# Attention with a gated expert layer on one core: the two score products put side by side, and the third weight matrix's low part moved from GpSimd to VectorE

## The chip, the cores and the metric

One core of one Trainium2 chip runs the whole program. The metric is device time in microseconds, the median of repeated runs. Five engines run their own instruction lists in order and meet through semaphores: TensorE (PE in the profile, its weight loads PEld), VectorE (DVE), ScalarE (ACT), GpSimd (POOL) and SyncE (SP), which issues most DMAs.

## The reference

The input has 32 rows of 256 tokens of width 256. Every row goes through cross attention with 16 heads over its own 256 context tokens, then every token through a shared gated layer and the two best of eight experts.

```python
def attention(memory, query, b, seq_len):
    Q = _split_heads(query, 16) * dh ** (-0.5)
    logits = einsum('bhqd,bhkd->bhqk', Q, Kh) + b
    logits = logits + MASK_VALUE * (1.0 - valid)[:, None, None, :]
    return einsum('bhqk,bhkd->bhqd', softmax(logits), Vh)

def ffn(x, ...):
    shared = (silu(x @ sw1) * (x @ sw2)) @ sw3
    w, idx = top_k(softmax(x @ rw + rb), 2)
    gates = sum(w / sum(w) * one_hot(idx, 8))
    routed = einsum('betd,bte->btd', (silu(x @ ew1) * (x @ ew2)) @ ew3, gates)
    return shared + routed

x = x + attention(ctx, layernorm(x), b, n)
x = x + ffn(layernorm(x), ...)
```

## The kernel before, in words

The kernel has two phases. Nothing is reordered by a scheduler: each engine's list is the order in which its Python block writes the instructions, and the same `iteration` or `tile` is written once for every engine.

**Attention phase** (to about 965 us of the span). One call of `iteration(i, p)` for row b = 2i + p. It finishes the scores of row b, starts those of row b + 1, ends the attention of row b - 1 and runs the shared layer of row b - 2. p is 0 for even rows and 1 for odd ones; rows 6 to 27 are a loop over pairs, the others are written out. On TensorE an iteration has eight steps (`step(s, turns, after)`, L979). In a step stand:

- `scores_t` (L915, matmul at L922): transposed scores of row b for one pair of heads into `st_ps`; ScalarE takes the exponential of them (L846) and so frees `st_ps` for the next step;
- `scores` (L900, matmul at L910): plain scores, two steps behind, into `s_ps`, which VectorE reduces to a row maximum in two halves (`maximum`, L653, L659). In steps 0 and 1 they are the last two of row b, in steps 2 to 7 the first six of row b + 1. A half of `s_ps` is written only when the maximum of the same half before it is done (semaphore `max_done`, L908);
- `weigh` (L927, matmul at L936) in even steps: probabilities times values;
- `turns`: transposes. Step 2 has `turn_o` (L1030), the finished attention output, on which VectorE's reciprocal waits (L714); step 4 has `turns4`, step 5 `turns5` (both L896), step 6 `turn_xn` (L1076), the normalised row, which ScalarE copies for the router;
- `after`: more transposes, the shared layer's `ff_up` (L951, in steps 0, 1, 3, 4; each waits for VectorE's `fh` of the slice before, L683), `ff_down` (L964, steps 6 and 7) and the router (L1091).

VectorE's own list in an iteration is long: six maxima of row b + 1 and two of row b, both layer norms, the gated unit of four slices (L680, L683), and in even rows five parts of the routing tables as well (`place`).

**Expert phase** (from about 965 us). 45 tiles: 30 of 512 tokens, then 15 half tiles of 256 (n = 30 to 44). Each float32 matmul is made of three terms with a rounded high part and a low part of each operand, so each weight matrix is split: ScalarE writes the high part (`w_part`, L1433), and the low part is the difference of two arrays in SBUF. Tile n splits the weights of tile n + 1. In full tiles VectorE writes all three low parts (L1508). In half tiles VectorE writes the first two, and GpSimd the third (`w3_part`, L1288, the subtraction at L1292), between its scatter-adds of the finished rows (L1311) and its copies of the next rows' gates and indices (L1298, L1304). A half tile has four slices `hc`. For each, TensorE makes gate and up (L1369), ScalarE the SiLU (L1453), VectorE the product `h_full` (L1516), ScalarE its high part `h_hi` (L1459), VectorE its low part `h_lo` (L1520). Gate and up of slice hc wait for `h_full` of slice hc - 2. After slice 0 TensorE does the down product (L1389) of the tile before, then transposes the next rows (`turn`, L1352). SyncE loads the weights of a later tile into `w_raw` once all three low parts of the buffer's old content are written.

Of the kernel before, what the change touches and what calls it, by code (L numbers as in the profile page):

```python
# [24 lines left out]
F32 = mybir.dt.float32  # L25
# [44 lines left out]
def hold(eng, passed, ready, value):  # L70

    if not isinstance(value, int) or value > 0:
        eng.wait_ge(ready, value)
        eng.sem_inc(passed, 1)
# [223 lines left out]
def attention_phase(nc, sh, rt, x, ctx, itok, att_b, rw, rb, out, xn_dram, slots_dram, ident, first_rows, first_w, first_split):  # L298
# [7 lines left out]
    HALF = S * 2  # L306
# [6 lines left out]
    U = PAIRS  # L313
# [3 lines left out]
    w_hi, w_lo, w_hi_ready, w_lo_ready, w3_lo_ready = first_split  # L317
# [6 lines left out]
    with ExitStack() as st:  # L324
# [95 lines left out]
        part = lambda t, n: t[:, :, :, n * DH:(n + 1) * DH]  # L420
# [467 lines left out]
        def _(pe):  # L888
# [26 lines left out]
            def scores_t(b, p, u):  # L915
                pe.wait_ge(qm_rows_ready, QB * b + u // 2 + 1)
                for kt in range(J):
                    for hh in range(2):
                        if kt == 0:
                            wait_for(pe, exp_done, 2 * (U * b + u) - 1 + hh)  # L920
                        c0 = (hh * J + kt) * S
                        last = t.matmul(st_ps[:, c0:c0 + S], k_rows[p][half[hh], u, kt * P:kt * P + P],  # L922
                                        qm_rows[half[hh], u, :], start=True, stop=True)
                        if kt == J - 1:
                            last.then_inc(st_done, 1)
# [43 lines left out]
            def iteration(i, p, prev=True, cur=True, nxt=True, nxt2=True, nxt3=True, pair=True, old=True,  # L969
                          zero=True, feed=True, ffn=True, fin=True):  # L970
                b = 2 * i + p
                q = 1 - p
# [6 lines left out]
                def step(s, turns=(), after=()):  # L979


                    if cur:
                        scores_t(b, p, s)
                    wb, wp, wg = (b - 1, q, G - 1) if s == 0 else (b, p, s // 2 - 1)
                    weighs = s % 2 == 0 and (prev if s == 0 else cur)
                    for f in turns:
                        f()
                    if weighs:
                        weigh(wb, wp, wg)
                    if s < 2 and cur:  # L990
                        scores(b, p, U - 2 + s)
                    elif s >= 2 and nxt:
                        scores(b + 1, q, s - 2)
                    for f in after:
                        f()

# [141 lines left out]
def expert_phase(nc, sh, rt, xn_dram, slots_dram, shared_w, routed_w, out, ident, rows0, w_raw0,  # L1138
# [8 lines left out]
    LAST = N // 2  # L1147
    W1, W2, W3 = 0, DC * HID, 2 * DC * HID
    PART = DC * HID
# [9 lines left out]
    with ExitStack() as st:  # L1159
# [120 lines left out]
        @block.gpsimd  # L1280
        def _(pool):
            g = nc.gpsimd
            g.iota(run_i[:], pattern=[[1, 1]], base=0, channel_multiplier=1).then_inc(run_ready, 1)
            for row in range(sh.B - 4, sh.B):
                rt.scatter(pool, row // 2, row % 2, slots_dram[0:sh.SPARE0, :])
            for p in range(2):
                pool.wait_ge(rt.scattered[p], 16 * ROW_T * sh.B)
            def w3_part(i, p):  # L1288
                n = 2 * i + p
                hold(pool, passed, w_hi_ready, 3 * n + 3)  # L1290
                cols = slice(2 * PART, 3 * PART)
                g.tensor_tensor(w_lo[p][:, cols], w_raw[p][:, cols], w_hi[p][:, cols].bitcast(F32), ALU.subtract)\  # L1292
                    .then_inc(w3_lo_ready, 1)

            def take_meta(i, p, w):

                hold(pool, passed, rows_ld[p], 16 * i + 16)
                g.tensor_copy(meta[p][:, 0:w // P, :], rows[p][:, 0:w // P, D:D + 2]).then_inc(meta_ready, 1)  # L1298

            def add(i, p, w, landed):  # L1300

                n, m = 2 * i + p, w // P // 2
                hold(pool, passed, meta_ready, n + 1)
                g.tensor_copy(idx[p][:, 0:2 * m], meta[p][:, 0:2 * m, 1]).then_inc(idx_ready, 1)  # L1304
                hold(pool, passed, added, landed)
                for k in range(2):
                    hold(pool, passed, y_ready, 2 * n + k + 1)
                    if k == 0:
                        hold(pool, passed, idx_ready, n + 1)
                    for c in range(m * k, m * k + m):  # L1310
                        g.indirect_dma_start(out, bass.IndirectOffsetOnAxis(ap=idx[p][:, c:c + 1], axis=0),  # L1311
                                             y_out[p][:, c, :], None, compute_op=ALU.add).then_inc(added, 16)

            def tile(i, p, part, w_before=T, w3=False, w_after=T):

                before, after = ((i - 1, 1), (i, 1)) if p == 0 else ((i, 0), (i + 1, 0))
                add(*before, w_before, added_by(2 * i + p - 1, part))
                if w3:
                    w3_part(*after)
                if w_after:  # L1320
                    take_meta(*after, w_after)

            take_meta(0, 0, T)
            take_meta(0, 1, T)
            tile(0, 1, 0)
            with pool.Fori(1, SINGLE // 2 - 1) as i:
                tile(i, 0, 0)
                tile(i, 1, 0)
            tile(SINGLE // 2 - 1, 0, 0)
            tile(SINGLE // 2 - 1, 1, 0, w_after=HALF)  # L1330
            tile(SINGLE // 2, 0, 0, T, True, HALF)
            with pool.Fori(SINGLE // 2, LAST - 1) as i:
                tile(i, 1, 1, HALF, True, HALF)
                tile(i + 1, 0, 1, HALF, True, HALF)
            tile(LAST - 1, 1, 1, HALF, True, HALF)
            tile(LAST, 0, 1, HALF, w_after=None)
            add(LAST, 0, HALF, added_by(N - 1, 1))
            pool.wait_ge(added, added_by(N, 1))
# [152 lines left out]
        def _(dve):  # L1491
# [19 lines left out]
            def tile(i, p, w=T, w_before=T, w_after=T, final=False, between=()):  # L1511
                n = 2 * i + p
                after = (i, 1) if p == 0 else (i + 1, 0)
                for hc in range(HC):
                    dve.wait_ge(silu_done, HC * n + hc + 1)
                    v.tensor_tensor(h_full[hc % 2][:, 0:w], act_g[hc % 2][:, 0:w], up[:, hc % 2, 0:w], ALU.mult).then_inc(h_done, 1)  # L1516
                    if w == T and hc > 0:
                        w_part(*after, hc - 1)
                    dve.wait_ge(h_hi_ready, HC * n + hc + 1)
                    v.tensor_tensor(h_lo[p][:, hc, 0:w], h_full[hc % 2][:, 0:w], h_hi[p][:, hc, 0:w].bitcast(F32), ALU.subtract)\  # L1520
                        .then_inc(h_lo_ready, 1)
                    if w == HALF and hc == 0 and not final:
                        for k in range(2):
                            w_part(*after, k)
                    if hc == 0 and not final:
                        x_part(*after, w_after)
                    if 0 < hc <= len(between):
                        between[hc - 1]()
# [137 lines left out]
```

## Time and profile before

| | |
|---|---|
| median of 3 runs | 1736.39 us (1735.51 to 1738.57) |
| the profiled execution's own time | 1738.21 us |
| its span | 1736.0 us |
| PE busy | 1585.1 us, 91% of the span |
| DVE busy | 1262.4 us, 73% |
| ACT busy | 973.9 us, 56% |
| POOL busy | 929.9 us, 54% |
| mean granted TensorE clock | 0.965 |

The span is one execution; its own time has what lies around the span too (2.2 us). Busy shares are means over two phases with different limits, so the prediction reads the two phases apart.

### The profile page before, as it was taken

What the parts mean: (1) busy time and instruction counts of PE and PEld (TensorE: products, weight loads), DVE (VectorE), ACT (ScalarE), POOL (GpSimd) and SP (SyncE); (2) the same over time, 40 slices, a digit from 0 to 9 for tenths busy, and PEclk for the clock granted to TensorE, in tenths of its full rate; (3) what the DMA queues carried; (4) which work ended last, traced back from release to release, by engine and by line L of the source; (5) the groups of instructions that cost most, each with busy time, mean ns of one, the idle gap of its engine ahead of it and who ended that gap; (6) DMA issues with size and microseconds to landing.
All of it is one profiled execution on the core that took longest, in us unless ns stands there. A gap on an engine that the chain in (4) does not pass through costs nothing. (4 is left out here: it accounts for less than half of the span.)

```text
span 1736.0 us, 40722 instructions
## 1 busy us (share of the span) xinstructions
PE 1585.1 (91%) x12580; PEld 1321.8 (76%) x12580; DVE 1262.4 (73%) x2911; ACT 973.9 (56%) x1814; POOL 929.9 (54%) x1352
## 2 busy tenths in 40 slices
PE   5999999999999999999999479999999999988886
PEld 3677777777777777777776368888989898888776
DVE  6888888888888888888887465656565555567764
ACT  3765555555555555555556145656555555555553
POOL 6455676666667666666764354444443434354444
PEclk9999999999999999999999689999999999999888
DMA  6323233232323324233323466666666666666662
GB/s 211 113 74 112 98 113 101 90 128 79 122 96 110 102 89 130 79 122 96 110 92 117 139 184 163 139 161 142 160 139 161 140 160 137 143 159 163 171 163 26
DMA packets 164489, 218.56 MB, mean 126 GB/s; under 512 B 12492, under 2 KB 123596, under 8 KB 164428
## 3 DMA queue, kind: packets, MB, share of 16 engines
q1 hardware_dynamic: 136684, 181.20, 32.5%
q0 software_dynamic: 27744, 36.59, 13.0%
q8 instruction: 33, 0.54, 0.1%
q14 instruction: 28, 0.23, 0.0%
HBM read 141.09 MB, written 76.66 MB: 125 GB/s over the span
## 5 line engine op out<-in xcount | busy, mean ns | idle before, releaser
L1311 POOL DMA_INDIRECT out_rows<-y_out,idx x150 | 236.1, 1574 | 405.1 <-ACT y_out L1444 356.4
L659 DVE TENSOR_REDUCE negm<-s_ps 128x2 f32<-128x512 f32 x512 | 328.3, 682 | 22.8 <-PE s_ps L910 20.1
L846 ACT ACTIVATE prob<-st_ps 128x512 f32<-128x512 f32 x512 | 279.9, 603 | 38.8 <-PE st_ps L922 32.4
L1389 PE MATMUL y<-w_hi,h_hi 128*128 128x256 f32 x600 | 175.4, 292 | 13.2 <-DVE h_lo L1520 13.2
L1520 DVE TENSOR_TENSOR h_lo<-h_full,h_hi 128x512 fp32r<-128x512 f32 (+1 forms) x180 | 148.0, 822 | 53.2 <-ACT h_hi L1459 53.2
L858 ACT CAST k_rows<-tp 128x512 fp32r<-128x512 f32 x128 | 75.4, 589 | 190.6 <-PE tp L896 190.6
L1389 PE MATMUL y<-w_lo,h_hi 128*128 128x256 f32 x600 | 174.0, 290 | 0.0
L1389 PE MATMUL y<-w_hi,h_lo 128*128 128x256 f32 x600 | 173.7, 290 | 0.0
L1453 ACT ACTIVATE act_g<-gate 128x512 f32<-128x512 f32 (+1 forms) x180 | 94.9, 527 | 130.5 <-PE up L1369 130.2
L951 PE MATMUL ff<-fx_hi,w_hi 128*128 128x256 f32 x448 | 139.8, 312 | 28.2 <-DVE fh L683 28.1
L1508 DVE TENSOR_TENSOR w_lo<-w_raw,w_hi 128x1024 fp32r<-128x1024 f32 x118 | 143.3, 1224 | 29.4 <-ACT w_hi L1433 29.4
L910 PE MATMUL s_ps<-k_rows,q_rows 64*128 64x256 f32 x1024 | 141.2, 327 | 23.6 <-DVE negm L659 20.6
L1369 PE MATMUL gate<-x_hi,w_hi 128*128 128x512 f32 (+1 forms) x360 | 135.3, 376 | 29.7 <-DVE h_full L1516 23.6
L294 POOL DMA_INDIRECT slot_rows<-stages,idx_s x128 | 129.8, 1014 | 56.3 <-issue 28.9
L910 PEld LDWEIGHTS s_ps<-k_rows,q_rows 64*128 64x128 f32 x1024 | 86.9, 189 | 93.9 <-issue 55.2
L1502 DVE TENSOR_TENSOR x_lo<-tp_e,x_hi 128x1024 fp32r<-128x1024 f32 (+1 forms) x45 | 47.1, 1046 | 153.1 <-ACT x_hi L1428 152.8
L1459 ACT CAST h_hi<-h_full 128x512 fp32r<-128x512 f32 (+1 forms) x180 | 98.8, 549 | 96.5 <-DVE h_full L1516 96.5
L1516 DVE TENSOR_TENSOR h_full<-act_g,up 128x512 f32<-128x512 f32 (+1 forms) x180 | 107.4, 597 | 56.7 <-ACT act_g L1453 56.2
L936 PE MATMUL pv<-prob,v_and_one 128*32 128x256 f32 x2048 | 139.8, 391 | 1.2 <-ACT prob L846 1.2
L922 PE MATMUL st_ps<-qm_rows,k_rows 64*128 64x256 f32 x1024 | 135.7, 334 | 3.4 <-ACT prob L846 3.4
L1433 ACT CAST w_hi<-w_raw 128x1024 fp32r<-128x1024 f32 x132 | 136.2, 1042 | 0.7 <-DMA w_raw<-in_L_ffn_ew 0.7
L1389 PEld LDWEIGHTS y<-w_hi,h_hi 128*128 128x128 f32 x600 | 119.6, 199 | 16.8 <-DVE h_lo L1520 15.6
(212 smaller groups left out, 4469.9 us busy)
## 6 DMA issues: line engine op xcount, KB each, us to landing
w_raw<-in_L_ffn_ew SPq DMA_DIRECT2D x129, 512.0 KB, 4.8
slot_rows<-zeros SPq DMA_DIRECT2D x43, 516.0 KB, 9.5
stages<-xn_rows SPq DMA_DIRECT2D x64, 258.0 KB, 5.1
c_in<-in_ctx SPq DMA_DIRECT2D x32, 512.0 KB, 4.3
rows<-slot_rows SPq DMA_DIRECT2D x28, 516.0 KB, 4.3
xn_rows<-xn SPq DMA_DIRECT2D x32, 258.0 KB, 2.7
x_in<-in_x SPq DMA_DIRECT2D x32, 256.0 KB, 4.5
x_res<-in_x SPq DMA_DIRECT2D x32, 256.0 KB, 2.8
```

The lines of the kernel that those rows point to most:

```text
L659: v.tensor_reduce(negm[:, j, mine], s_ps[:, a * HALF:(a + 1) * HALF].rearrange("p (h s) -> p h s", h=2), AX.X, ALU.max, negate=True).then_ ...
L846: a.activation(prob[:, s % 4, cols], st_ps[:, cols], ACT.Exp).then_inc(exp_done, 1)
L910: last = t.matmul(s_ps[:, c0:c0 + S], q_rows[half[hh], pair, j * P:j * P + P], k_rows[p][half[hh], pair, :], start=True, stop=True)
L922: last = t.matmul(st_ps[:, c0:c0 + S], k_rows[p][half[hh], u, kt * P:kt * P + P], qm_rows[half[hh], u, :], start=True, stop=True)
L936: last = t.matmul(pv[OW * r:OW * (r + 1), g % 2, :], v_cols[p][:, kt, h, :], prob[:, u % 4, c0:c0 + S], start=(kt == 0), stop=(kt == J - 1))
L951: last = t.matmul(ff[:, n, :], a[:, at:at + P], x_part[:, c, :], start=(k == 0), stop=(k == 5))
L1311: g.indirect_dma_start(out, bass.IndirectOffsetOnAxis(ap=idx[p][:, c:c + 1], axis=0), y_out[p][:, c, :], None, compute_op=ALU.add).then_in ...
L1369: last = t.matmul(bank[:, hc % 2, 0:w], a[:, at:at + P], b[:, c, 0:w], start=(k == 0), stop=(k == 3 * DC - 1))
L1389: last = t.matmul(y[:, k, c * D:(c + 1) * D], a[:, hc, tok:tok + P], b[:, at:at + D], start=(m == 0), stop=(m == 3 * HC - 1))
L1433: a.copy(w_hi[p][:, cols], w_raw[p][:, cols]).then_inc(w_hi_ready, 1)
L1508: v.tensor_tensor(w_lo[p][:, cols], w_raw[p][:, cols], w_hi[p][:, cols].bitcast(F32), ALU.subtract)\
L1520: v.tensor_tensor(h_lo[p][:, hc, 0:w], h_full[hc % 2][:, 0:w], h_hi[p][:, hc, 0:w].bitcast(F32), ALU.subtract)\
```

## The change

In each attention step `scores` stands right behind `scores_t`, ahead of the step's `turns` and of `weigh`. In half tiles VectorE writes the third low part, behind its third `h_lo`, and GpSimd no longer does.

```diff
@@ TensorE, attention, step(s, turns, after)
                     if cur:
                         scores_t(b, p, s)
+                    if s < 2 and cur:
+                        scores(b, p, U - 2 + s)
+                    elif s >= 2 and nxt:
+                        scores(b + 1, q, s - 2)
                     wb, wp, wg = (b - 1, q, G - 1) if s == 0 else (b, p, s // 2 - 1)
                     weighs = s % 2 == 0 and (prev if s == 0 else cur)
                     for f in turns:
                         f()
                     if weighs:
                         weigh(wb, wp, wg)
-                    if s < 2 and cur:
-                        scores(b, p, U - 2 + s)
-                    elif s >= 2 and nxt:
-                        scores(b + 1, q, s - 2)
                     for f in after:
                         f()
@@ GpSimd, expert phase
-            def w3_part(i, p):
-                n = 2 * i + p
-                hold(pool, passed, w_hi_ready, 3 * n + 3)
-                cols = slice(2 * PART, 3 * PART)
-                g.tensor_tensor(w_lo[p][:, cols], w_raw[p][:, cols], w_hi[p][:, cols].bitcast(F32), ALU.subtract)\
-                    .then_inc(w3_lo_ready, 1)
@@ GpSimd, tile(i, p, part, ...)
                 add(*before, w_before, added_by(2 * i + p - 1, part))
-                if w3:
-                    w3_part(*after)
                 if w_after:
                     take_meta(*after, w_after)
@@ VectorE, tile(i, p, ...), in the loop over hc
                     if w == HALF and hc == 0 and not final:
                         for k in range(2):
                             w_part(*after, k)
+                    if w == HALF and hc == 2 and not final:
+                        w_part(*after, 2)
```

On TensorE, steps 5 and 6 of an attention iteration before (an `ff_up` ahead of them, an `ff_down` behind):

```order
L922 MATMUL st_ps<-qm_rows,k_rows 128x256 x4
L896 MATMUL tp<-ident_r,q_tok 128x128 x8
L910 MATMUL s_ps<-k_rows,q_rows 128x256 x4
L922 MATMUL st_ps<-qm_rows,k_rows 128x256 x4
L1076 MATMUL tp<-ident,xn 128x128 x4
L936 MATMUL pv<-prob,v_and_one 32x256 x8
L910 MATMUL s_ps<-k_rows,q_rows 128x256 x4
L964 MATMUL ff<-w_hi,fh_hi 128x256
```

The same place with the change:

```order
L922 MATMUL st_ps<-qm_rows,k_rows 128x256 x4
L910 MATMUL s_ps<-k_rows,q_rows 128x256 x4
L896 MATMUL tp<-ident_r,q_tok 128x128 x8
L922 MATMUL st_ps<-qm_rows,k_rows 128x256 x4
L910 MATMUL s_ps<-k_rows,q_rows 128x256 x4
L1076 MATMUL tp<-ident,xn 128x128 x4
L936 MATMUL pv<-prob,v_and_one 32x256 x8
L964 MATMUL ff<-w_hi,fh_hi 128x256
```

In step 5 the plain scores moved ahead of eight transposes, in step 6 ahead of the transposes of the normalised row and of `weigh`, so that the two `scores` of steps 5 and 6 now have only the eight transposes and one `scores_t` between them.

On VectorE, the second half of a half tile with the change (line numbers of the changed kernel, nine less than before here; register work is left out):

```order
L1511 TENSOR_TENSOR h_lo<-h_full,h_hi 128x256
L1507 TENSOR_TENSOR h_full<-act_g,up 128x256
L1511 TENSOR_TENSOR h_lo<-h_full,h_hi 128x256
L1499 TENSOR_TENSOR w_lo<-w_raw,w_hi 128x1024
L1507 TENSOR_TENSOR h_full<-act_g,up 128x256
L1511 TENSOR_TENSOR h_lo<-h_full,h_hi 128x256
```

The fourth row is new; it stands ahead of the last slice's `h_full`. GpSimd's list of a half tile before, from which it came:

```order
L1304 CAST idx<-meta 128x2
L1311 DMA out_rows<-y_out,idx 8704x256
L1311 DMA out_rows<-y_out,idx 8704x256
L1292 TENSOR_TENSOR w_lo<-w_raw,w_hi 128x1024
L1298 COPY meta<-rows 128x4
```

With the change the fourth of these rows is gone, and the copy of the next rows' gates follows the two scatter-adds directly.

## Rows read from the trace of the kernel before

**Rows 1.** Windows: stretches, busy time and count of PE, PEld, DVE, ACT, POOL, clock, DMA.

```profile
200.00:800.00 600.00, 562.96 (x5310) 444.00 (x5308) 516.26 (x1459) 349.26 (x699) 390.14 (x682) 0.98 0.31 102
1560.00:1720.00 160.00, 131.48 (x947) 128.10 (x947) 109.35 (x134) 85.96 (x172) 72.88 (x61) 0.89 0.56 143
```

**Rows 2.** Waits, 200 to 800 us: who waited for whom, total, times, longest.

```profile
PE ff L951 <- DVE fh L683: 22.4, 23, 1.5
```

**Rows 3.** Timeline of PE, an even row, steps 2 and 3: start, length, instruction.

```profile
503.33 1.09 PE L1030 MATMUL tp<-ident,oT 128*128 128x128 f32 x8
...
508.40 0.90 PE L896 MATMUL tp<-ident_r,q_tok 128*128 128x128 f32 x8
```

**Rows 4.** Timeline of DVE, the same row.

```profile
504.02 0.26 DVE L714 RECIPROCAL rec<-tp 128x16 f32<-128x16 f32 x1 [0.98 <-PE tp L1030]
...
506.63 1.28 DVE L659 TENSOR_REDUCE negm<-s_ps 128x2 f32<-128x512 f32 x2
...
518.44 1.28 DVE L659 TENSOR_REDUCE negm<-s_ps 128x2 f32<-128x512 f32 x2
...
523.09 0.17 DVE L779 TENSOR_TENSOR logits<-tp,rb_sb 128x16 f32 x1 [0.90 <-PE tp L1091]
```

**Rows 5.** Timeline of PE, the same row, steps 6 and 7.

```profile
518.46 0.63 PE L1076 MATMUL tp<-ident,xn 128*128 128x128 f32 x4
...
520.01 0.50 PE L910 MATMUL s_ps<-k_rows,q_rows 64*128 64x256 f32 x4
520.45 0.39 PE L964 MATMUL ff<-w_hi,fh_hi 128*128 128x256 f32 x1
...
523.24 0.51 PE L922 MATMUL st_ps<-qm_rows,k_rows 64*128 64x256 f32 x4
...
523.99 0.89 PE L896 MATMUL tp<-ident_r,q_tok 128*128 128x128 f32 x8
```

**Rows 6.** Timelines of DVE, POOL and PE, the odd row before it.

```profile
476.98 1.47 DVE L731 TENSOR_TENSOR x<-att,x_res 128x512 f32<-128x512 f32 x1
...
486.83 1.29 DVE L659 TENSOR_REDUCE negm<-s_ps 128x2 f32<-128x512 f32 x2 [0.30 <-PE s_ps L910]
...
476.63 1.27 POOL L550 TENSOR_TENSOR k_tok<-c_in,k_tok 128x512 fp32r<-128x512 f32 x1
...
489.29 0.38 PE L964 MATMUL ff<-w_hi,fh_hi 128*128 128x256 f32 x1
```

**Rows 7.** Windows: two even rows just behind the waits of step 3.

```profile
508.50:512.50 4.00, 4.00 (x24) 3.71 (x24) 3.93 (x15) 1.46 (x3) 0.37 (x1) 0.58 0.21 66
387.00:391.00 4.00, 4.00 (x47) 3.29 (x44) 3.93 (x15) 2.53 (x6) 0.47 (x1) 1.00 0.25 66
```

**Rows 8.** Half tiles, by line: count, ns min/median/max, first and last start; last row busy, mean.

```profile
L1520 DVE TENSOR_TENSOR h_lo<-h_full,h_hi x63: 424/426/3574, 1525.7 to 1724.6; 128x256 fp32r<-128x256 f32 x60, 128x512 fp32r<-128x512 f32 x3
...
L1292 POOL TENSOR_TENSOR w_lo<-w_raw,w_hi x14: 2764/2927/2969, 1542.9 to 1709.4; 128x1024 fp32r<-128x1024 f32 x14
...
L1508 DVE TENSOR_TENSOR w_lo<-w_raw,w_hi 128x1024 fp32r<-128x1024 f32 x26 | 30.7, 1222 | 6.8 <-ACT w_hi L1433 6.8
```

**Rows 9.** Timeline of PE, half tiles: the transposes that end each tile's down product.

```profile
1536.65 0.60 PE L1352 MATMUL tp_e<-ident,rows 128*128 128x128 f32 x4
...
1600.32 0.60 PE L1352 MATMUL tp_e<-ident,rows 128*128 128x128 f32 x4
1611.27 0.60 PE L1352 MATMUL tp_e<-ident,rows 128*128 128x128 f32 x4
...
1705.47 0.60 PE L1352 MATMUL tp_e<-ident,rows 128*128 128x128 f32 x4
```

**Rows 10.** Timelines of DVE and POOL from 1600.32; chain of waits, one gate product.

```profile
1605.27 2.83 DVE L1520 TENSOR_TENSOR h_lo<-h_full,h_hi 128x256 fp32r<-128x256 f32 x1 [0.47 <-ACT h_hi L1459]
...
1604.84 2.97 POOL L1292 TENSOR_TENSOR w_lo<-w_raw,w_hi 128x1024 fp32r<-128x1024 f32 x1
...
1638.03 0.71 PE gate L1369 x6
```

More of the change, by code:

```diff
@@ L1312, in add, with tile @@
                                              y_out[p][:, c, :], None, compute_op=ALU.add).then_inc(added, 16)
-            def tile(i, p, part, w_before=T, w3=False, w_after=T):
+            def tile(i, p, part, w_before=T, w_after=T):
                 before, after = ((i - 1, 1), (i, 1)) if p == 0 else ((i, 0), (i + 1, 0))
                 add(*before, w_before, added_by(2 * i + p - 1, part))
-                if w3:
-                    w3_part(*after)
                 if w_after:
@@ L1330, in _ @@
             tile(SINGLE // 2 - 1, 1, 0, w_after=HALF)
-            tile(SINGLE // 2, 0, 0, T, True, HALF)
+            tile(SINGLE // 2, 0, 0, T, HALF)
             with pool.Fori(SINGLE // 2, LAST - 1) as i:
-                tile(i, 1, 1, HALF, True, HALF)
-                tile(i + 1, 0, 1, HALF, True, HALF)
-            tile(LAST - 1, 1, 1, HALF, True, HALF)
+                tile(i, 1, 1, HALF, HALF)
+                tile(i + 1, 0, 1, HALF, HALF)
+            tile(LAST - 1, 1, 1, HALF, HALF)
             tile(LAST, 0, 1, HALF, w_after=None)
```

## The prediction

> **What bounds the kernel now.** I read the windows first, for the two places that the change touches. In the attention phase TensorE is busy 563 of 600 us at a clock of 0.98, with VectorE at 516 beside it; in the half tiles TensorE is busy only 131 of 160 us, at 0.89 [rows 1]. So attention is bound by TensorE with VectorE close behind, and half tiles by something else. Then the waits: what TensorE waits for in attention is VectorE, above all `fh` ahead of `ff_up` (22.4 us in 23 waits over 20 rows) [rows 2]. The timelines show where the two engines are tied. In step 2 VectorE stands idle until `turn_o` (0.98 us), then works without a gap up to the maxima of steps 3 to 6; at the end of step 6 it is idle again until the router (0.90 us) [rows 4]. So from `turn_o` to `ff_up` of step 4 VectorE sets the pace, and from there round to the next `turn_o` TensorE does. A delay of TensorE in step 6 is therefore paid in full, one of `turn_o` goes through VectorE. Last, the half tiles: there one `h_lo` in four lasts up to 3.57 us where the median is 0.43, and the 14 GpSimd subtractions of about 2.93 us are as many as the long ones [rows 8].
>
> **Half tiles.** *What goes.* The `h_lo` at 1605.27 took 2.83 us instead of 0.43, so 2.40 us too long [rows 8, 10], and what it has beside it is GpSimd's subtraction from 1604.84 on, which ends at 1607.8, 0.3 us ahead of it [rows 10]. With that gone I take the 2.40 us as gone: TensorE waits for `h_full`, which stands behind it on VectorE. *What comes.* VectorE does the subtraction itself for 1.22 us [rows 8], ahead of the last `h_full`. ScalarE's `h_hi` and the down product's last terms wait for that one, so I count 1.2 us on the path. GpSimd is late nowhere without it: its next copy only comes earlier. SyncE's next weight load waits for this low part: GpSimd ended it at 1607.8, VectorE would at 1605.27 + 0.43 + 1.22 = 1606.9, so no load starts later, and the DMA queues, busy 0.56 of the time [rows 1], have room for tiles a quarter shorter.
>
> *The period.* 13 tiles lie between the transposes at 1536.65 and 1705.47, 12.99 us each; where the long `h_lo` falls late in the tile the period is only 10.95 us (1600.32 to 1611.27) [rows 9], elsewhere it also stops gate and up. The short tile shows what is left when TensorE isn't stopped as well: 10.95 - 2.40 + 1.2 = 9.75 us. The gain is 13 x (12.99 - 9.75) = **42 us**; the fourteenth tile's share I leave as margin. Bounds: if the new place costs as much as the short tile's stall, the period stays 10.95, a gain of 26.5 us; on the other side TensorE's own work is the floor, twelve groups of six matmuls (eight for gate and up, four for down) of 0.71 us and the transposes of 0.60, 9.1 us [rows 9, 10], a gain of 50 us.
>
> A rule of the Trainium skill speaks against this part: Perfetto Trace Analysis (Optimizing Scalar/DVE Operations) says that a saturated VectorE may be relieved by handing work to GpSimd, and adds that the two share an SBUF port, so that it might not help. By its first half the change would add 14 x 1.22 = 17 us; the measured 2.40 us of blocking decides for the second half.
>
> **Attention, step 6.** The plain scores now need the maximum of step 5's scores before TensorE may go on to `turn_xn` and `weigh`; before, those two covered it. In an even row this maximum starts at 518.44 [rows 4]. How TensorE follows a maximum is seen in step 3: it started at 506.63, and the instruction behind the scores at 508.40, 1.77 us later [rows 3, 4]. So `turn_xn` starts at 518.44 + 1.77 = 520.21 instead of 518.46. From `turn_xn` over `weigh` it is 1.55 us (518.46 to 520.01), then `ff_down` follows directly, at 521.76 instead of 520.45 [rows 5]: **+1.31 us**. Queued behind the waiting scores are `turn_xn`, which ScalarE copies for the router, and `weigh`; the 1.5 us of `ff_down` still cover that copy. VectorE gives nothing back, as it waits for the router behind them. In an odd row the maximum itself waited 0.30 us for its scores, which now come earlier, so it starts at 486.53; `ff_down` then at 486.53 + 1.77 + 1.55 = 489.85 instead of 489.29 [rows 6]: **+0.56 us**.
>
> **Attention, step 2.** `turn_o` comes behind both products. The pair takes 0.75 us where it already stands together (523.24 to 523.99, step 7), one product alone 0.44 (520.01 to 520.45) [rows 5]: `turn_o` is 0.31 us later, VectorE's chain with it, and TensorE's `ff_up` of step 4 behind that: **+0.31** in even rows. In odd rows VectorE's add at 476.98 takes 1.47 us beside a GpSimd subtraction from 476.63 on [rows 6], whose end isn't moved; I take the delay as swallowed there (0, bound 0.31).
>
> **Steps 0, 4 and 5.** A pair saves 2 x 0.44 - 0.75 = 0.13 us of TensorE. In step 4 the wait for `fh` eats it, in step 5 the pair replaces one that was there across the step's end (scores of 5, `scores_t` of 6). In step 0 it counts where TensorE sets the pace into the next row, from even to odd rows: -0.13 in odd ones.
>
> **Sum of attention.** Even rows with the shared layer and routing: b = 4 to 28, 13 rows x (1.31 + 0.31) = 21 us. Odd rows b = 3 to 29, 14 x (0.56 - 0.13) = 6 us. The few others I leave at zero. 27 us, 31 with the upper bound.
>
> **The clock.** After the waits of step 3 the granted clock fell to 0.58 over four microseconds in some even rows, in others it stayed at 1.00 [rows 7]; so it was in 8 of the 12 even rows from 199 to 868 us, in none of the odd ones, whose wait in step 3 is shorter. Half speed is the 1.2 GHz level. Such a fall costs TensorE at most 0.42 x 4 = 1.7 us; rows that have one lack the wait for `fh` of up to 1.5 us [rows 2] in turn and are no longer, so it is hidden today, and I take 1.3 us. The new wait of step 6 stands before `turn_xn` and `weigh` in the same way, but nothing waits behind it, so a fall there is paid. I take one in half of the even rows: 6.5 x 1.3 = **8 us**; bounds 0 and 27 x 1.3 = 35.
>
> **Sum.** Against the profiled execution's own 1738.2 us: -42 + 27 + 8 = -7, so 1731. That execution lies 1.8 us over the median of the runs shown, so I forecast **1729** for the median.
>
> **The rivals.**
> *A, slower: the clock.* If the waits of step 6 drop the clock in nearly every row, attention costs 27 + 35 = 62 us, and the time is 1736 + 62 - 42 = 1756. It decides from (42 - 27) / 1.3 = 12 falls in the 27 rows on. For it: the wait in even rows is longer than that of step 3; against it: odd rows, whose wait is short, show no fall, nor do the waits for `fh`. Chance 0.14.
> *B, slower: VectorE's new work* eats what GpSimd's absence gives, period 10.95: 1736 - 26.5 + 35 = 1745. For it: it stands ahead of the `h_full` on which three engines meet. Chance 0.08. *B2*: the long `h_lo` isn't GpSimd's doing and stays: 1736 + 14 x 1.2 + 35 = 1788. Equal counts and the place beside each other speak against it. Chance 0.03.
> *C, no fall of the clock:* -42 + 27 = -15, 1721. Chance 0.25.
> *D, the pairs win:* if the maxima come early enough, only what a pair saves is left: 32 rows x 4 x 0.13 = 17 us less, and 1736 - 42 - 17 = 1677. Against it stands the start of the maximum at 518.44, behind VectorE's gated unit. Chance 0.06. The Trainium skill has the rule behind such a gain, TensorEngine Tiling (Array Packing), Tiling Modes: changing the tiling mode drains TensorE, and both products use the same 64-row mode. The 0.13 us agrees with it.
>
> **The numbers.** My forecast has 0.44 and by itself spans 1722 to 1740. Within 0.2% (3.5 us, about what measurements of this kernel tell apart) means 1733 to 1740. Faster: C, D and 0.30 of the forecast, 0.61. Same: 0.12 of the forecast and 0.02 of B, 0.14. Slower: the rest, 0.25. The range 1712 to 1748 leaves out D, B2 and the far half of A.
>
> **What would show it.** Right: every `h_lo` near 0.43 us, half tiles near 9.75 us apart; in step 6 a new wait of TensorE's `s_ps` for `negm`, over 1 us in even rows and about half that in odd ones; rows of the loop about 1.6 and 0.4 us longer than today; the attention phase ending 27 to 35 us later. Wrong: long `h_lo` without GpSimd beside them, or no wait in step 6, or a low clock behind step 6 in odd rows as well, or weights that land too late for a 10 us tile.

## The result and the profile after

| | before | after |
|---|---|---|
| median of the paired runs | 1737.48 us (1735.51 to 1742.36, 4 runs) | 1719.71 us (1718.49 to 1720.21, 4 runs) |
| span of the profiled execution | 1736.0 us | 1717.1 us |
| mean granted clock | 0.965 | 0.969 |

The ratio is 0.9893 (95% interval 0.9871 to 0.9915), 17.8 us faster. The forecast was 7.4 us faster (1729 against 1736.4): the sign and the range held, the size was less than half.

Line numbers of the expert phase are nine lower in the changed kernel. First the windows, over the stretches of [rows 1] (the second one is shorter, as half tiles end sooner):

```profile
200.00:800.00 600.00, 549.83 (x5133) 436.64 (x5131) 477.27 (x1423) 341.51 (x679) 378.95 (x658) 0.97 0.30 102
1560.00:1680.00 120.00, 115.73 (x945) 112.77 (x944) 86.48 (x145) 84.37 (x172) 53.24 (x50) 1.00 0.83 215
```

In the half tiles TensorE, busy 131 of 160 us before, is now busy 116 of 120 us, at a granted clock of 1.00 where it had 0.89. Two of the tile periods before show what that is: the short one of the prediction, and a long one.

```profile
1600.32:1611.27 10.95, 9.60 (x78) 9.19 (x77) 7.98 (x11) 6.31 (x15) 6.03 (x5) 1.00 0.51 113
1623.53:1637.43 13.90, 11.62 (x77) 11.42 (x77) 8.98 (x12) 7.25 (x16) 6.00 (x5) 0.81 0.75 213
```

The 11 long periods before had 0.81 to 0.93, the two short ones and all of the changed kernel 1.00. So in the long ones TensorE's own work took longer as well, in the one shown by 2 us for about as many matmuls. How much of a period's gain is the clock's and how much the shorter wait's is not told apart.

Attention went the other way: in the same 600 us TensorE gets through 5133 matmuls instead of 5310. But VectorE's busy time fell by more than its instructions did, from 516 to 477 us, 7.6% against 2.5% (1459 to 1423). The prediction had nothing of the kind.

**Half tiles.** The `h_lo` group (count, shortest, median and longest in ns), and the transposes that end a tile:

```profile
L1511 DVE TENSOR_TENSOR h_lo<-h_full,h_hi x70: 424/426/693, 1521.5 to 1705.6; 128x256 fp32r<-128x256 f32 x60, 128x512 fp32r<-128x512 f32 x10
```

```profile
1564.34 0.60 PE L1343 MATMUL tp_e<-ident,rows 128*128 128x128 f32 x4
...
1690.34 0.60 PE L1343 MATMUL tp_e<-ident,rows 128*128 128x128 f32 x4
```

The longest `h_lo` was 3.57 us [rows 8] and is 0.69 us now (a full tile's). From 1564.34 to 1690.34 lie 13 periods of 9.69 us; the forecast was 9.75. On VectorE the third low part stands where the diff put it, and costs what the others do:

```profile
1578.92 0.51 DVE L1511 TENSOR_TENSOR h_lo<-h_full,h_hi 128x256 fp32r<-128x256 f32 x1 [0.47 <-ACT h_hi L1450]
1579.35 1.21 DVE L1499 TENSOR_TENSOR w_lo<-w_raw,w_hi 128x1024 fp32r<-128x1024 f32 x1
1581.37 0.43 DVE L1511 TENSOR_TENSOR h_lo<-h_full,h_hi 128x256 fp32r<-128x256 f32 x1 [0.47 <-ACT h_hi L1450]
```

**Attention.** The waits of TensorE from 200 to 800 us (total, times, longest), the first row from the kernel before, the others with the change:

```profile
PE s_ps L910 <- DVE negm L659: 12.1, 30, 0.9
```

```profile
PE s_ps L910 <- DVE negm L659: 28.0, 54, 1.2
PE ff L951 <- DVE fh L683: 20.1, 26, 1.6
```

The wait for `fh` is about as it was [rows 2]. That for the maximum grew by 15.9 us. Of the 28.0 us, 7.6 in 16 waits stand in step 6 of even rows; the rest stands ahead of step 3's scores, which are earlier now too, up to 1.2 us in even rows and 0.51 + 0.22 in odd ones. The prediction has no term for step 3. The run `pair_not6` below keeps those waits, and its rows are within 0.1 us of what they were before the change. Steps 5 and 6 of an even row on TensorE (b = 14), then the maximum that it waits for:

```profile
471.61 0.70 PE L922 MATMUL st_ps<-qm_rows,k_rows 64*128 64x256 f32 x4
473.03 0.38 PE L910 MATMUL s_ps<-k_rows,q_rows 64*128 64x256 f32 x1 [0.72 <-DVE negm L659]
473.63 0.50 PE L910 MATMUL s_ps<-k_rows,q_rows 64*128 64x256 f32 x3 [0.21 <-DVE negm L659]
474.06 0.66 PE L1076 MATMUL tp<-ident,xn 128*128 128x128 f32 x4
...
```

```profile
472.29 1.28 DVE L659 TENSOR_REDUCE negm<-s_ps 128x2 f32<-128x512 f32 x2
```

From the start of the maximum to `turn_xn` it is 474.06 - 472.29 = 1.77 us, the very distance read from step 3 [rows 3, 4]. The next odd row has no such wait, and two other things are new in it:

```profile
491.61 1.27 POOL L550 TENSOR_TENSOR k_tok<-c_in,k_tok 128x512 fp32r<-128x512 f32 x1
...
492.93 0.68 DVE L731 TENSOR_TENSOR x<-att,x_res 128x512 f32<-128x512 f32 x1
...
500.57 0.40 PE L910 MATMUL s_ps<-k_rows,q_rows 64*128 64x256 f32 x4
500.90 0.88 PE L896 MATMUL tp<-ident_r,q_tok 128*128 128x128 f32 x8
501.70 0.70 PE L922 MATMUL st_ps<-qm_rows,k_rows 64*128 64x256 f32 x4
502.57 0.88 PE L910 MATMUL s_ps<-k_rows,q_rows 64*128 64x256 f32 x4 [0.17 <-issue]
```

VectorE's add at 492.93 takes 0.68 us, not 1.47 [rows 6]: GpSimd's subtraction ended at 492.88, just ahead of it. And the scores of step 5 stand ahead of the eight transposes: their maximum no longer waits for them, as it did by 0.30 us [rows 6], and starts 12.65 us behind `turn_o` (501.62 in a row from 488.97 on) instead of 13.81 (486.83 in one from 473.02 on). Step 6 has 0.17 us of idle time left. The grouped rows of that add for 200 to 800 us (busy time, mean ns), before and after:

```profile
L731 DVE TENSOR_TENSOR x<-att,x_res 128x512 f32<-128x512 f32 x20 | 24.4, 1218 | 0.0
```

```profile
L731 DVE TENSOR_TENSOR x<-att,x_res 128x512 f32<-128x512 f32 x19 | 15.2, 802 | 0.0
```

**The clock**, 2 us behind the start of `turn_xn` in two even rows (b = 16, b = 14):

```profile
538.10:542.10 4.00, 4.00 (x32) 3.55 (x26) 0.20 (x2) 0.00 (x0) 1.98 (x3) 0.73 0.00 0
476.06:480.06 4.00, 3.99 (x40) 3.71 (x40) 1.53 (x5) 1.52 (x4) 2.92 (x5) 1.00 0.00 0
```

In the first the granted clock is 0.73, part of the window at the 1.2 GHz level, and TensorE gets through 32 matmuls instead of 40. That row lasts 33.31 us, the other 31.77. Such a stretch is called a fall below. Behind step 6 four of the 13 even rows have one (b = 6, 10, 16, 22), and no odd row from b = 3 on. Falls behind step 3, which the kernel before had in 8 even rows, are still there. This is b = 12, from 5.2 us behind its `turn_o` on:

```profile
400.35:404.35 4.00, 4.00 (x25) 3.79 (x26) 3.93 (x15) 1.29 (x3) 0.42 (x1) 0.58 0.21 66
```

The row lasts 31.79 us, as long within 0.1 us as b = 14 and 26, which have no fall at all. Two rows at 0.50 in this place (b = 8 and 20) are 0.2 to 0.3 us longer. So behind step 3 a fall costs little or nothing, behind step 6 it costs 1.5 us. From b = 6 to 26 four even rows have it behind step 6, five behind step 3 (b = 8, 12, 18, 20, 24), and none has both.

**Where the time went**, in spans, with a row's length taken from one `turn_o` to the next:

| part | before | after | difference | forecast |
|---|---|---|---|---|
| 13 half-tile periods | 168.8 | 126.0 | -42.8 | -42 |
| last transposes to the end (the fourteenth tile) | 30.5 | 26.8 | -3.8 | 0 ("margin") |
| even rows b = 4 to 28 (13), falls included | 396.0 | 419.4 | +23.4 | +21 and +8 |
| odd rows b = 3 to 29 (14) | 419.7 | 422.1 | +2.4 | +6 |
| b = 1, 2 and 30 | 72.7 | 75.2 | +2.6 | 0 |
| ahead of `turn_o` of b = 1 | 59.3 | 58.5 | -0.8 | 0 |
| sum | | | -19 | -7 |

Of the odd rows' 2.4 us b = 3 alone has 2.2; its granted clock is 0.95, and that of b = 1 0.93, where both had 1.00 before. From b = 9 to b = 27 odd rows are 0.1 us shorter than they were.

### The profile page after: what moved, and what is told of

The parts are those of the page before. It is cut to its first block and busy times, and to the rows that moved or that the text cites. A ratio compares the mean times of both kernels' runs of the same rounds, so it can differ in the third digit from the quotient of the medians.

```text
span 1717.1 us, 40708 instructions
## 1 busy us (share of the span) xinstructions
PE 1572.3 (92%) x12580; PEld 1313.0 (76%) x12580; DVE 1206.7 (70%) x2925; ACT 976.2 (57%) x1814; POOL 906.3 (53%) x1338
## 5 line engine op out<-in xcount | busy, mean ns | idle before, releaser
L1499 DVE TENSOR_TENSOR w_lo<-w_raw,w_hi 128x1024 fp32r<-128x1024 f32 x132 | 160.5, 1225 | 29.0 <-ACT w_hi L1424 29.0
L1380 PE MATMUL y<-w_hi,h_hi 128*128 128x256 f32 x600 | 171.5, 286 | 9.6 <-DVE h_lo L1511 9.6
L1380 PE MATMUL y<-w_hi,h_lo 128*128 128x256 f32 x600 | 169.7, 283 | 0.0
L1380 PE MATMUL y<-w_lo,h_hi 128*128 128x256 f32 x600 | 169.7, 283 | 0.0
L294 POOL DMA_INDIRECT slot_rows<-stages,idx_s x128 | 129.3, 1010 | 56.4 <-issue 28.4
L910 PEld LDWEIGHTS s_ps<-k_rows,q_rows 64*128 64x128 f32 x1024 | 95.2, 192 | 75.4 <-DVE negm L659 58.7
L936 PE MATMUL pv<-prob,v_and_one 128*32 128x256 f32 x2048 | 143.6, 400 | 1.2 <-ACT prob L846 1.2
L922 PE MATMUL st_ps<-qm_rows,k_rows 64*128 64x256 f32 x1024 | 140.0, 339 | 3.6 <-ACT prob L846 3.4
L1511 DVE TENSOR_TENSOR h_lo<-h_full,h_hi 128x512 fp32r<-128x512 f32 (+1 forms) x180 | 108.0, 600 | 50.2 <-ACT h_hi L1450 50.2
L951 PE MATMUL ff<-fx_hi,w_lo 128*128 128x256 f32 x448 | 130.1, 291 | 0.0
```

The lines of the kernel that those rows point to most:

```text
L294: g.indirect_dma_start(xn_rows, bass.IndirectOffsetOnAxis(ap=self.idx[p][:, c, j:j + 1], axis=0), self.stages[:, p, c, j, :], None).then_i ...
L910: last = t.matmul(s_ps[:, c0:c0 + S], q_rows[half[hh], pair, j * P:j * P + P], k_rows[p][half[hh], pair, :], start=True, stop=True)
L936: last = t.matmul(pv[OW * r:OW * (r + 1), g % 2, :], v_cols[p][:, kt, h, :], prob[:, u % 4, c0:c0 + S], start=(kt == 0), stop=(kt == J - 1))
L951: last = t.matmul(ff[:, n, :], a[:, at:at + P], x_part[:, c, :], start=(k == 0), stop=(k == 5))
L1380: last = t.matmul(y[:, k, c * D:(c + 1) * D], a[:, hc, tok:tok + P], b[:, at:at + D], start=(m == 0), stop=(m == 3 * HC - 1))
L1499: v.tensor_tensor(w_lo[p][:, cols], w_raw[p][:, cols], w_hi[p][:, cols].bitcast(F32), ALU.subtract)\
```

## The experiments

In several of them only the steps in which the two products stand together differ. The TensorE block then reads as follows; `plain()` holds the two calls of `scores` from the diff of the change, and the text names the steps in `PAIRED`:

```diff
                     if cur:
                         scores_t(b, p, s)
+                    if s in PAIRED:
+                        plain()
                     ...
                     if weighs:
                         weigh(wb, wp, wg)
+                    if s not in PAIRED:
+                        plain()
```

"Typical row" below is the length at which most rows of a kind in the loop agree within 0.1 us, rows with a clock fall left out. In the kernel before it is 30.5 us (even) and 30.33 (odd), in the changed kernel 31.77 and 30.26.

**1 and 2. One part alone.** `w3_only` is the changed kernel with no step paired; `pair_only` is the kernel before with all eight paired.

> Only the third low part on VectorE; the scores stand where they stood before. Theory: about 47 us faster than before, 1690 (1686 to 1695); rows of the loop 30.4 us as before, half tiles 9.7 us apart, no h_lo of 256 columns over 0.6 us. Rival (the parts interact): outside 1680 to 1700.

Measured: 1693.06 us against 1738.21, ratio 0.9743 (0.9721 to 0.9764). Half tiles are 9.68 us apart, rows as before (even 30.5, odd 30.31).

```profile
L1517 DVE TENSOR_TENSOR h_lo<-h_full,h_hi x63: 424/426/686, 1526.6 to 1678.6; 128x256 fp32r<-128x256 f32 x60, 128x512 fp32r<-128x512 f32 x3
```

> Only the two score products put together; GpSimd keeps the third low part in half tiles. Theory (the parts add up, attention pays for the wait of step 6): about 28 us slower than before, 1765 (1759 to 1770); even rows of the loop near 31.8 us or 33.3 where the clock falls in step 6, odd rows 30.3; half tiles still 13 us apart with long h_lo. Rival (what the changed kernel won in half tiles came with the attention order): under 1750, half tiles shorter than 12.5 us.

Measured: 1759.35 us, ratio 1.0132 (1.0104 to 1.0159). Even rows sum to 419.4 us and odd ones to 421.6, as in the changed kernel. The long `h_lo` are back (longest 3843 ns); half tiles are 12.61 us apart here, 4.8 us less over 13 than before, which is why +27.2 us up to `turn_o` of b = 30 is +22.1 in the span at the end. So the change is a gain of 45 us and a loss of 27. The parts add up but for those 4.8 us: with the third low part on GpSimd, two of the 13 periods are short before and four here.

**3 and 4. Which step costs.** The changed kernel with step 6 taken out of the pairs (`pair_not6`), and with step 2 taken out (`pair_not2`). The second also puts my first theory for the short add to the test: that `turn_o`, 0.3 us later, lets VectorE come to it behind GpSimd's subtraction.

> The changed kernel, but in step 6 the plain scores stand behind weigh again; in all other steps together. Theory (step 6 makes the cost): even rows about 30.5 us, no wait of TensorE for negm in step 6, no low clock behind step 6, odd rows 30.2; about 1700 (1695 to 1705). Rival (the later turn_o of step 2 and its clock fall make the cost): even rows stay at 31.5 or more, 1714 or more.

Measured: 1693.67 us, ratio 0.9752 (0.9731 to 0.9772), 26 us under the changed kernel and level with `w3_only`; the time is a little under the theory's range. Typical rows 30.48 and 30.44, the odd ones 0.2 us longer than the theory had them. Step 6 is the whole net cost of the reorder. The add there:

```profile
L731 DVE TENSOR_TENSOR x<-att,x_res 128x512 f32<-128x512 f32 x20 | 23.0, 1150 | 0.0
```

> The changed kernel, but in step 2 the plain scores stand behind turn_o and weigh again. Theory (the 0.3 us later turn_o moves VectorE's add of odd rows out of GpSimd's subtraction and so pays for step 6 there): the add of odd rows takes 1.4 us again, TensorE waits about 0.5 us for negm in step 6 of odd rows, odd rows 30.6 to 30.9 us, even rows 0.3 us shorter than in the changed kernel; 1718 to 1724. Rival (the add was freed by something else): the add stays at 0.8 us, odd rows at 30.2, 1712 to 1716.

Measured: 1709.55 us (1707.97 to 1723.54), ratio 0.986 (0.9811 to 0.991), under the ranges of both expectations. Typical rows 31.60 and 30.03. Against the changed kernel step 2 costs 31.77 - 31.60 = 0.17 us in an even row and 0.23 in an odd one. The add:

```profile
L731 DVE TENSOR_TENSOR x<-att,x_res 128x512 f32<-128x512 f32 x20 | 16.3, 816 | 0.0
```

That theory falls: with the later `turn_o` and no pair in step 6 the add stays long, with the pair in step 6 and the earlier `turn_o` it is short. What frees it is step 6. The wait there makes the even row 1.3 us longer for TensorE and VectorE, but it holds GpSimd less, whose subtraction in the next odd row is then over in time. The traces show it: counted from `turn_o` of b = 15, the add starts at 3.96 us each time, and the subtraction ends at 4.88 us in the kernel before, at 4.77 in `pair_not6`, at 3.91 in the changed kernel and at 4.13 in `pair_not2`. Why GpSimd is held less is the same block once more, in the even row ahead (b = 14). Its subtraction `fx_lo` and VectorE's comparison `beats` of the router's logits, with both inputs in SBUF, before and with the change:

```profile
462.33 1.30 POOL L581 TENSOR_TENSOR fx_lo<-xnT,fx_hi 128x512 fp32r<-128x512 f32 x1 [0.18 <-POOL fx_hi L579]
462.58 1.20 DVE L790 TENSOR_TENSOR beats<-logits 128x128 f32 x1
```

```profile
476.94 1.30 POOL L581 TENSOR_TENSOR fx_lo<-xnT,fx_hi 128x512 fp32r<-128x512 f32 x1 [0.18 <-POOL fx_hi L579]
478.49 0.29 DVE L790 TENSOR_TENSOR beats<-logits 128x128 f32 x1
```

Counted from the row's `turn_o`, `fx_lo` starts at 19.70 and 19.74 us, so step 6 doesn't move it; `beats`, behind the router, moves from 19.95 to 21.29, out from beside it, and takes 0.29 us instead of 1.20. GpSimd's further work in the row starts from what follows `beats`, and so comes only 0.43 us later (21.43 to 21.86) in a row that is 1.38 us longer. From 200 to 800 us `beats` has a mean of 784 ns before, 732 in `pair_not6`, and 287 in the changed kernel and in `pair_not2`.

**5 and 6. What blocks `h_lo`.** `w3_only`, with one more GpSimd instruction in the place of the old subtraction, on arrays of its own. In one kernel it reads and writes, in the other it only writes. What it writes is not used.

```diff
+            def extra(i, p):
+                hold(pool, passed, w_hi_ready, 3 * (2 * i + p) + 3)
+                g.tensor_tensor(beside_out[:], beside_in[:], beside_in[:], ALU.subtract).then_inc(beside_done, 1)
```

In the second kernel its last line is this, over three times as many columns:

```diff
+                g.memset(beside_out[:], 0.0).then_inc(beside_done, 1)
```

> The third low part on VectorE and the old order of the scores; in each half tile GpSimd does besides a subtraction of the same size on arrays of its own, whose result nobody uses. Theory (GpSimd's reading of SBUF blocks those VectorE instructions that have both inputs in SBUF): instructions of over 2 us come back among h_lo or w_lo of the half tiles, about 14 of them, half tiles 11.5 to 13.5 us apart, 1715 to 1745. Rival (what cost time was that the third low part came late, or its semaphore): 1690 to 1697, h_lo at 0.43 us.

> The same, but GpSimd's extra work in each half tile is a fill of three times as many elements, which reads nothing from SBUF. Theory: no long h_lo, 1690 to 1698. Rival (any long GpSimd instruction blocks VectorE): as with the subtraction, 1715 or more.

Measured: `beside_reads` 1740.25 us (ratio 1.0008, 0.999 to 1.0026), half tiles 13.08 us apart. `beside_writes` 1694.16 us (0.9748, 0.9721 to 0.9775), 9.72 us apart. The rows of `h_lo` and of the added instruction, of the first and of the second kernel:

```profile
L1527 DVE TENSOR_TENSOR h_lo<-h_full,h_hi x53: 424/426/3393, 1560.5 to 1728.4; 128x256 fp32r<-128x256 f32 x53
...
L1300 POOL TENSOR_TENSOR beside_out<-beside_in x14: 2287/2474/2485, 1545.8 to 1713.6; 128x1024 fp32r<-128x1024 f32 x14
```

```profile
L1525 DVE TENSOR_TENSOR h_lo<-h_full,h_hi x52: 424/426/429, 1554.6 to 1678.1; 128x256 fp32r<-128x256 f32 x52
...
L1298 POOL MEMSET beside_out<- x14: 3252/3258/3265, 1542.7 to 1667.8; 128x3072 f32 x14
```

The added instruction that reads brings back the whole loss, though nobody waits for its result. The one that only writes lasts longer (3.26 us against 2.47) and leaves every `h_lo` under 0.43. Each of the 14 fills runs beside two `h_lo` and one `w_lo` of VectorE, so it had its chances to block them. The kernel before shows the block instruction by instruction: each of its 14 long `h_lo` ends 0.29 or 0.30 us behind the end of the subtraction beside it, whether it started up to 0.37 us ahead of that one or up to 0.43 us behind it. So what was lost in the half tiles was a GpSimd subtraction, which reads SBUF, beside VectorE's instructions with two inputs in SBUF; the 1.2 us of work that VectorE took over is small beside it. The two added instructions differ in their operation as well as in reading, and the runs alone don't part the two. The Trainium skill, SBUF — State Buffer, "Who interferes with whom", has the rule: a VectorE instruction with two SBUF inputs contends with a GpSimd instruction that reads SBUF and not with one that only writes. Both runs agree with it, with an `h_lo` of up to 3393 ns against 429.

**7. The same block in attention.** `w3_only`, with GpSimd's copy of the values moved behind its keys and the first norm. GpSimd then reaches its subtraction earlier in the row, without any wait on TensorE.

```diff
-                if nxt:
-                    pool.wait_ge(c_ld[1 - p], 16 * (i + p + 1))
-                    hold(pool, passed_pool, pv_done, G * b)
-                    g.tensor_copy(v_cols[1 - p][:, :, :, 0:DH], c_v[1 - p]).then_inc(v_ready, 1)
                 ...
+                if nxt:
+                    pool.wait_ge(c_ld[1 - p], 16 * (i + p + 1))
+                    hold(pool, passed_pool, pv_done, G * b)
+                    g.tensor_copy(v_cols[1 - p][:, :, :, 0:DH], c_v[1 - p]).then_inc(v_ready, 1)
```

> The third low part on VectorE and the old order of the scores; in the attention phase GpSimd copies the values behind its keys and the first norm, not ahead of them, so that its subtraction of the keys ends 0.6 us earlier. Theory (this subtraction holds up VectorE's add of odd rows, which stands on the path to ff_up of step 4): the add takes 0.9 to 1.1 us in odd rows, odd rows 29.7 to 30.1 us, even rows as before; 1684 to 1690. Rival (the add is off the path): rows as before, 1691 to 1695.

Measured: 1683.36 us, ratio 0.9681 (0.9654 to 0.9709), 10 us under `w3_only`. Odd rows last 29.22 us, 1.1 less than there, which is more than I expected; three even rows (b = 8, 22, 28) are 1.3 to 1.9 us longer, and there the granted clock behind step 3 is 0.50 or 0.51 over 4 us; the other even rows of the loop, at 0.57 to 0.71, last 30.5 to 30.6 us as in `w3_only`. VectorE's rows behind `turn_o` and TensorE's wait for `fh`:

```profile
L731 DVE TENSOR_TENSOR x<-att,x_res 128x512 f32<-128x512 f32 x20 | 18.7, 936 | 0.0
L745 DVE TENSOR_SCALAR x_in<-x_in,mv,rq 128x256 f32<-128x256 f32 x40 | 15.2, 420 | 0.0
L737 DVE TENSOR_SCALAR rq<-rstd,q_scale 128x2 f32<-128x2 f32 x20 | 4.5, 223 | 0.0
```

```profile
PE ff L951 <- DVE fh L683: 5.6, 11, 0.6
```

In `w3_only` these three had means of 1200, 460 and 386 ns, and TensorE waited 23.6 us for `fh`. The move thus freed two more instructions of VectorE than the add. It shows that VectorE's chain behind `turn_o` sets the odd row, and that GpSimd's order stretches that chain. Which of the three gave how much is not told apart.

**8. Step 6 alone.** `w3_only` with the pair in step 6 only.

> The third low part on VectorE; the score products stand together in step 6 alone. Theory (step 6 holds TensorE and VectorE back by 1.2 us in even rows, GpSimd not, and that frees the add of the odd row that follows): even rows 31.6 us, or 33.1 with a low clock behind step 6, odd rows 30.0, the add of odd rows at 0.7 to 0.8 us; 1704 to 1714. Rival (the add was freed by the pairs of the other steps): the add at 1.4 us and odd rows at 30.4 or more.

Measured: 1738.04 us (1731.57 to 1744.80, ten runs), ratio 0.9994 (0.9974 to 1.0014). A miss by 24 us at least. The typical rows came as reckoned: even 31.81, +1.31 over `w3_only`. Odd 30.35, though step 6 does wait there, 0.58 us in two pieces (the row from 500.7 us on, without a fall), because the add is short (803 ns) and gives as much back:

```profile
514.45 0.38 PE L910 MATMUL s_ps<-k_rows,q_rows 64*128 64x256 f32 x1 [0.36 <-DVE negm L659]
515.05 0.50 PE L910 MATMUL s_ps<-k_rows,q_rows 64*128 64x256 f32 x3 [0.22 <-DVE negm L659]
```

Most of the rest are clock falls, in nine of the 13 even rows and in six of the 14 odd ones, 1.5 us each. (The profiled execution, 1744.80 us, is 52.6 us longer in its span than that of `w3_only`. The even rows have 30.2 of this, the odd ones 11.1; the other 11 lie ahead of b = 3 and from b = 30 on.) Windows 2 us behind `turn_xn`: an even row, the odd row after it, and a later odd row.

```profile
421.10:425.10 4.00, 4.00 (x34) 3.17 (x26) 0.21 (x2) 0.00 (x0) 1.98 (x3) 0.80 0.00 0
452.46:456.46 4.00, 4.00 (x40) 3.12 (x32) 0.15 (x2) 0.00 (x0) 1.91 (x2) 0.88 0.00 0
517.48:521.48 4.00, 3.99 (x41) 3.72 (x40) 1.36 (x5) 1.28 (x3) 2.48 (x5) 1.00 0.00 0
```

So rival A's mechanism is real, in odd rows too. That raised the question whether step 5's pair, which takes the wait out of odd rows, is what keeps the changed kernel from it.

**9. Steps 5 and 6.**

> The third low part on VectorE; the products stand together in steps 5 and 6. Theory (the earlier scores of step 5 take away the wait of step 6 in odd rows, and with it most falls of the clock): odd rows 30.0 to 30.3 without a wait for negm in step 6, no falls in odd rows, even rows 31.6 with 2 to 5 falls of 1.6 us; 1706 to 1718. Rival (the falls come with the wait of even rows, whatever step 5 does): 8 or more even rows at 33.3 us, 1722 or more.

Measured: 1722.95 us (1717.34 to 1726.62), ratio 0.993 (0.9906 to 0.9954). The profiled execution (1717.3) has typical rows of 31.83 and 29.93, three falls, none of them in odd rows: the trace is as the theory said, step 5's pair takes 30.35 - 29.93 = 0.42 us from an odd row. The median is out of the theory's range and just past the rival's bound, and the runs lie 9 us apart, so the number of falls seems to change from run to run (their mean clock goes from 0.964 to 0.973). This run doesn't decide how many falls step 5 prevents.

**10 and 11. Versions.** The changed kernel with `v_late`'s move, and `v_late` with pairs in steps 0, 4 and 5 alone, where no new wait comes from them.

> The changed kernel with GpSimd's copy of the values behind its keys. Theory (in the changed kernel the add of odd rows is free already, so the move has nothing left to give there): odd rows 29.9 to 30.3, 1712 to 1720. Rival (the move gains by something else than the add): odd rows 29.2 as in the run of the move alone, 1703 to 1709.

Measured: 1710.10 us, ratio 0.9855 (0.9831 to 0.9879), between the two expectations. Typical rows 31.73 and 29.81. Of the move's 1.1 us in odd rows 0.45 are left here; the add was free already (802 ns in the changed kernel, 795 here).

> The third low part on VectorE, GpSimd's copy of the values behind its keys, and the products together in steps 0, 4 and 5, where TensorE has nothing new to wait for. Theory (a pair saves 0.1 us where TensorE sets the pace): 0 to 4 us below the run of the move alone, 1680 to 1684. Rival (the earlier scores upset VectorE's order or the clock): 1686 or more.

Measured: 1680.88 us, ratio 0.9685 (0.9661 to 0.971), the fastest of all: 57 us under the kernel before, 39 under the change as it stands. Typical even rows are 30.38 instead of 30.56 in `v_late`, so three pairs give 0.18 us there; odd rows 29.29 instead of 29.22, nothing. The interval overlaps that of `v_late`: the gain over it is not shown by the times.

## Why the prediction had the sign right and the size wrong

- **Half tiles, 13 x (12.99 - 9.75) = 42.** Measured 42.8, between the bounds, and experiments 5 and 6 show the cause that the step names. Rival B (1745) is out, B2 as well: no long `h_lo` is left without a reading GpSimd instruction beside it. One thing the step had without saying so: it worked from a short tile at a clock of 1.00, and so counted the clock that the long tiles get back.
- **"The fourteenth tile's share I leave as margin".** 3.8 us, mis-sized at nothing. It was a term, not a margin: the last tile loses its subtraction like the others.
- **Step 6, even rows, +1.31.** As forecast (`pair_6`, 31.81 against 30.50). `turn_xn` starts 16.86 us behind `turn_o` in b = 14, and the forecast gives 520.21 - 503.33 = 16.88.
- **Step 6, odd rows, +0.56: the step that failed.** The rule in it held: in b = 15 `turn_xn` starts 1.77 us behind the maximum. The start of that maximum was wrong: 486.53 - 473.02 = 13.51 us behind `turn_o` by the forecast, 12.65 measured. The earlier scores of step 5 were in the term, with 0.30 us. What it missed is the add, further up VectorE's list: in the even row the wait moves `beats` out from beside GpSimd's `fx_lo`, so GpSimd is held less than TensorE, its subtraction in the odd row is over in time, the add takes 0.68 us instead of 1.47, and all that stands behind it on VectorE comes 0.8 us earlier. In [rows 6] that add stands beside the subtraction; I used this only to "swallow" a delay, and applied the block between the two engines to half tiles alone. So `ff_down` comes 12.65 + 1.77 + 1.55 = 15.97 us behind `turn_o` (16.00 measured), 0.3 us earlier than before (489.29 - 473.02 = 16.27), where the forecast had it 0.56 later. Forecast +0.43 net for an odd row, measured -0.07 in the typical one: over 14 rows 7 us, the largest part of the error. That `pair_6` shows a wait of 0.58 us is no proof of the +0.56, as step 5 has no pair there.
- **Step 2, +0.31 in even and 0 in odd rows.** 0.17 and 0.23: present, but spread the other way, since the add that was to swallow it in odd rows is short now.
- **Steps 0, 4 and 5, -0.13 in odd rows.** In odd rows step 5 gives 0.42 where step 6 is paired, and 0.30 of that stood in the term of step 6; in even rows the three give 0.18 where I had none. With 0.17 for step 2 this leaves 1.31 + 0.17 - 0.18 = 1.30 for an even row, forecast 1.62, measured 31.77 - 30.5 = 1.3.
- **The clock, 6.5 x 1.3 = 8.** Four falls behind step 6 in the even rows, 1.5 us each, 6. The reading that a fall behind step 3 is hidden and one behind step 6 is paid held, but for 0.2 to 0.3 us in two rows. It went neither as rival C had it (none) nor as rival A (nearly every row); that A's price is real `pair_6` shows, with 15 falls. So the time's closeness to C's 1721 is luck.
- **Few other rows, 0.** +2.6, nearly all in b = 1, whose clock is lower.

In sum: attention 28.4 where 35 stood, half tiles 46.6 where 42 stood. Both errors have the same sign, and together they are larger than the forecast gain itself. That the attention phase ended 27.6 us later (`turn_o` of b = 31), inside the forecast 27 to 35, is partly luck: what was counted too much for even and odd rows is made up in part by lower clocks in b = 1 and 3, which stood nowhere in the sum. A difference of two large terms needs each of them to be whole.

Left open: what decides where the clock falls. In the changed kernel TensorE waits 0.73 and 0.22 us in step 6 of b = 10, 16 and 22, which have a fall there, and of b = 12, 14 and 18, which don't; b = 12 and 18 have theirs behind step 3, b = 14 has none. That a fall behind step 3 keeps one from step 6 is no rule: in `pair_6` b = 8, 14, 20 and 26 have both.

## What to carry to other kernels

Look at every VectorE instruction with two SBUF operands whose longest time is a multiple of its median, and for the GpSimd instruction that reads SBUF beside it; moving that one cost less here than it gave, even onto the busier engine, and a delay in one row undid a collision there and one in the next row. Two products that fit together on TensorE should stand together only in the steps where what frees their output is already done, or where another engine sets the pace: here step 6 is the wrong place, as 0.13 us saved there costs 1.3 of waiting and the clock now and then. Price each row type on its own, with what the *next* row gets back.

## What the runs showed of the hardware

- A GpSimd fill, which only writes, did not delay `h_lo` at all (3.26 us long, `h_lo` at most 429 ns), a subtraction, which reads, did by up to 2.97 us (3393 against 426 ns), at the same place in the list.
- Of each such pair in the half tiles VectorE's instruction ended last, even where the profile has it start first: the 14 long `h_lo` of the kernel before start between 0.37 us ahead of the subtraction beside them and 0.43 behind it, and all end 0.29 or 0.30 us behind its end.
- The falls behind step 6 came back every six rows in the loops of two kernels. In `pair_6` three rows running have one and the next three have none (such threes begin at 211.0, 402.2, 593.2 and 784.3 us), though the rows do the same work. In the changed kernel those of the rows that begin at 331.6, 519.2 and 707.1 us lie six rows apart, too. So the wait in a row doesn't by itself tell whether that row has a fall.
- What a low clock cost hung on its place in the row. In the changed kernel 0.58 over 4 us behind step 3 left the row at 31.79 us, against 31.77 without a fall; 0.73 behind step 6 made it 33.31.
